# Scan inputs from PSUM, with the parameter products inside the projection stage and the step sizes among the scans

**Profiler page.** The page is one execution under the profiler, slowest core; times in us unless marked ns, Lnnn a source line. Parts: engine busy times, 40 slices in busy tenths (PEclk is TensorE's granted clock), DMA queues, the critical chain, the costliest instruction groups (busy, mean ns, idle before and its releaser), DMA issues. The chain is left out here.

```text
span 1767.8 us, 23594 instructions
## 1 busy us (share of the span) xinstructions
PE 1588.8 (90%) x8286; PEld 1319.9 (75%) x8286; DVE 940.9 (53%) x1648; ACT 731.5 (41%) x1419; POOL 602.1 (34%) x576
## 2 busy tenths in 40 slices
PE   7899999999999697789999999999999998754778
PEld 5678888888888476677778888788878876643557
DVE  7525555555555656448324444444444465647972
ACT  6434444444444343437333333333333434334532
POOL 2234443443344200013224333343333330216951
PEclk9999999999999897789999999999999998856788
DMA  8400110110120263528321102022021207341002
GB/s 291 143 31 18 42 42 14 42 42 12 42 89 0 69 199 126 191 82 292 112 69 37 55 25 68 22 72 57 22 68 42 75 13 242 115 181 65 18 7 76
DMA packets 99950, 141.71 MB, mean 80 GB/s; under 512 B 20512, under 2 KB 64704, under 8 KB 95760
## 3 DMA queue, kind: packets, MB, share of 16 engines
q1 hardware_dynamic: 99856, 140.43, 24.7%
HBM read 118.88 MB, written 29.88 MB: 84 GB/s over the span
## 5 line engine op out<-in xcount | busy, mean ns | idle before, releaser
L67 PE MATMUL x_c_kp<-x_w_hi,x_ct_hi 128*128 128x512 f32 x512 | 210.6, 411 | 9.3 <-POOL x_ct_lo L761 5.9
L67 PE MATMUL x_c_vp<-x_w_hi,x_ct_hi 128*128 128x512 f32 x512 | 211.7, 414 | 2.0 <-ACT x_c_vv L618 2.0
L767 POOL TENSOR_TENSOR x_c_krr<-x_c_kms,minus_half 128x4 f32<-128x4 f32 x128 | 128.9, 1007 | 227.3 <-DVE x_c_kms L676 227.3
L69 PE MATMUL x_c_kp<-x_w_hi,x_ct_lo 128*128 128x512 f32 x512 | 201.7, 394 | 0.0
L68 PE MATMUL x_c_kp<-x_w_lo,x_ct_hi 128*128 128x512 f32 x512 | 201.1, 393 | 0.0
L618 ACT ACTIVATE x_c_vv<-x_c_vp 128x512 f32<-128x512 f32 x128 | 76.6, 598 | 300.4 <-PE x_c_vp L69 300.4
L69 PE MATMUL x_c_vp<-x_w_hi,x_ct_lo 128*128 128x512 f32 x512 | 200.4, 391 | 0.0
L68 PE MATMUL x_c_vp<-x_w_lo,x_ct_hi 128*128 128x512 f32 x512 | 200.2, 391 | 0.0
L761 POOL TENSOR_TENSOR x_ct_lo<-x_ct_raw,x_ct_hi 128x512 fp32r<-128x512 f32 x62 | 79.5, 1282 | 311.5 <-ACT x_ct_hi L604 311.5
L609 ACT ACTIVATE x_c_ksq<-x_c_kp 128x512 f32<-128x512 f32 x128 | 76.6, 599 | 211.0 <-PE x_c_kp L69 211.0
L772 POOL TENSOR_TENSOR x_c_k_lo<-x_c_kT,x_c_k_hi 128x512 fp32r<-128x512 f32 x114 | 146.9, 1288 | 0.0
(11 more groups left out here) (305 smaller groups left out, 3542.0 us busy)
## 6 DMA issues: line engine op xcount, KB each, us to landing
x_ct_raw<-ctxT SPq DMA_DIRECT2D x64, 256.0 KB, 2.8
x_o_raw<-wo SPq DMA_DIRECT2D x64, 256.0 KB, 6.0
x_q_raw<-wq SPq DMA_DIRECT2D x14, 1024.0 KB, 7.3
x_q_raw<-wkv SPq DMA_DIRECT2D x8, 1024.0 KB, 8.0
q_scratch<-x_ocur SPq DMA_DIRECT2D x32, 256.0 KB, 2.6
x_c_qcur<-q_scratch SPq DMA_DIRECT2D x16, 512.0 KB, 4.3
o_scratch<-x_ocur SPq DMA_DIRECT2D x16, 512.0 KB, 3.0
x_o_oraw<-o_scratch SPq DMA_DIRECT2D x32, 256.0 KB, 3.5
```

Source lines behind the costliest of these rows:

```text
L67: pe.matmul(out, a_hi, b_hi, start=first, stop=False)
L69: return pe.matmul(out, a_lo, b_hi, start=False, stop=last)
L767: pool.tensor_tensor(krr[:, j, :], kms[:, j, :], c.minus_half[:, 0:GRP], ALU.pow).then_inc(krr_done, 1)
```

**Old kernel.**

| | before |
|---|---|
| median of 3 runs | 1762.92 us (1761.78 to 1763.50) |
| profiled execution, own time | 1769.59 us |
| its span | 1767.8 us |
| TensorE busy in the span | 1588.8 us (90%) |
| VectorE busy | 940.9 us (53%) |
| ScalarE busy | 731.5 us (41%) |
| POOL busy | 602.1 us (34%) |
| `stage_scan_inputs` and `stage_scan` begin | about 1516 and 1556 us |

**Task.**

```python
proj = hidden_states @ W_in.T                      # 256 tokens (8 x 32), 512 -> 2048
u, gate = jnp.split(proj, 2, axis=-1)              # D = 1024 each
u = silu(causal_conv(u, conv_w, K=4) + conv_b)
ssm_p = u @ Wx.T                                   # -> 32 + 16 + 16
dt, Bm, Cm = jnp.split(ssm_p, [R, R + N], axis=-1) # each with an RMS norm and a weight
delta = softplus(dt @ Wdt.T + dt_bias)
# per time step, state (D, N = 16):
state = exp(delta * A) * state + (delta * u) * B
y = sum_n(state * C) + u * D_param
out = (y * silu(gate)) @ W_out.T
```

**Patch.** The convolution reads the projection in PSUM. ScalarE computes its first tap, with scale and bias, straight into `acc`; VectorE adds the three others. The parameter products come after the sixth of the eight pairs, in PSUM banks of their own, and norm, transposes, copies and the store of B and C belong to the first stage. The small loads are split into those for the convolution, ahead of the weights, and the others, behind them. The SiLU table is preloaded. In `stage_scan` the step-size products go to the banks of `h` and `yp`; the logarithms of the last two pairs stand between the first groups of decays, and the step sizes of pairs 1 to 3 after the first and second scan; POOL makes `du` for them in its loop; VectorE makes one early `x` and not two.

```diff
 @@ stage_scan_inputs, ScalarE
-            for m in range(pairs):
...
-                act.activation(ux[:, m % 2], pj[m % 4][:], ACT.Copy).then_inc(ux_done, 1)
...
+            def tap0(m):
...
+                    last = act.activation(acc[:, m % 2, cols], pj[m % 4][:, cols], ACT.Identity,
+                                          scale=conv_w[:, ch, MK - 1:MK], bias=conv_b[:, ch:ch + 1])
...
             make_hi(1)
+            tap0(0)
+            make_hi(2)
+            tap0(1)
+            activate(0)
+            tap0(2)
+            make_hi(3)
+            activate(1)
+            tap0(3)
+            activate(2)
+            gate(half_pairs)
+            activate(3)
+            gate(half_pairs + 1)
+            act.wait_ge(par_ready, 1)
+            act.activation(sq[:].rearrange("p t n -> p (t n)"), par[:], ACT.Square).then_inc(sq_done, 1)
+            gate(half_pairs + 2)
+            gate(half_pairs + 3)
 @@ VectorE
+            make_lo(dve, 1)
+            dve.wait_ge(conv_in, 16 * len(early_small))
-            dve.wait_ge(small_in, 16 * len(small))
-            make_lo(dve, 1)
...
-                            x3 = ux[:, b, k * TOK:(k + 1) * TOK].rearrange("p (b t) -> p b t", b=B)
+                        x3 = pj[m % 4][:, k * TOK:(k + 1) * TOK].rearrange("p (b t) -> p b t", b=B)
 @@ TensorE
+            for m in range(half_pairs + 2):
+                project(m)
+            pe.wait_ge(u_done, half_pairs)
+            pe.wait_ge(small_in, 16 * len(late_small))
+            for t in range(TT):
+                for k in range(MC):
+                    last = pe.matmul(par[:, t * MSP:(t + 1) * MSP], u[:, k, t * P:(t + 1) * P], wx[:, k, :],
+                                     start=k == 0, stop=k == MC - 1)
+            last.then_inc(par_ready, 1)
+            for m in range(half_pairs + 2, pairs):
+                project(m)
+            pe.wait_ge(n2_done, 1)
...
 @@ SyncE
+            sp.wait_ge(bcT_done, 1)
+            sp.dma_start(bc_dram, bcT[:]).then_inc(bc_out, 16)
 @@ stage_scan
-    EARLY = 2
+    EARLY = 1
-        dl = [dA[m // 2][:, m % 2 * W:(m % 2 + 1) * W] for m in range(MC // 2)]
+        dl = [h[:, 0:W], h[:, W:2 * W], yp[0][:], yp[1][:]]
 @@ ScalarE
+            logs(0)
+            logs(1)
...
                     last.then_inc(dA_done, 1)
+                    if at < 2:
+                        logs(2 + at)
                     if q == 0:
                         act.wait_ge(w_in[k % 2], 16 * (k // 2 + 1))
 @@ POOL
+            def inputs(m):
+                two = slice(2 * m, 2 * m + 2)
+                pool.wait_ge(d_done, m + 1)
+                pool.tensor_tensor(du[:, two, :], delta[:, two, :], u[:, two, :], ALU.mult).then_inc(du_done, 1)
+                pool.wait_ge(du_done, m + 1)
...
+                    if k == 1 and q == 0:
+                        inputs(1)
+                    if k >= 2 and k % 2 == 1 and q == 2 and k < MC - 1:
+                        inputs(k // 2 + 1)
 @@ VectorE
+            for m in range(MC // 2):
+                biased(m)
+            steps(0)
+            early(0)
...
+                    if at == 0:
+                        steps(1)
+                        dve.wait_ge(d_done, 2)
+                    if at == 1:
+                        steps(2)
+                        steps(3)
+                        dve.wait_ge(d_done, MC // 2)
```

More of the change, by code:

```diff
@@ L1405, with stage_scan_inputs @@
 MSP = MR + 2 * MN
-def stage_scan_inputs(c, win_dram, small, conv_w, conv_b, xT_hi, xT_lo, u, sg):
+def stage_scan_inputs(c, win_dram, early_small, late_small, conv_w, conv_b, wx, lnw, dtT, bcT, bc_dram, bc_out, xT_hi, xT_lo,
+                      u, sg):
     nc = c.nc
@@ L1413, in stage_scan_inputs @@
     pairs = MC
+    half_pairs = pairs // 2
     per = COLS // (2 * P)
+    PARTS = MSP // MN
     W = 2 * TOK
@@ L1420, in stage_scan_inputs @@
         wl = sb("mi_wl", [P, groups, DC, COLS], F32R)
-        ux = sb("mi_ux", [P, 2, W])
         acc = sb("mi_acc", [P, 2, W])
+        sq = sb("mp_sq", [P, TT, MSP])
+        ss = sb("mp_ss", [P, TT, PARTS])
+        s2 = sb("mp_s2", [P, TT])
+        ms = sb("mp_ms", [P, TT, PARTS])
+        rr = sb("mp_rr", [P, TT, PARTS])
+        n1 = sb("mp_n1", [P, TT, MSP])
+        n2 = sb("mp_n2", [P, TT, MSP])
         pj = [ps(f"mi_pj{i}", [P, W]) for i in range(4)]
+        par = ps("mp_par", [P, TT * MSP])
+        turn = ps("mp_turn", [MR, 2 * TOK])
         w_in = [sem(f"mi_w_in{i}") for i in range(groups)]
-        hi_done, lo_done, pj_ready, ux_done, conv_done, acc_done, out_done = (
-            sem(f"mi_{x}") for x in ("hi_done", "lo_done", "pj_ready", "ux_done", "conv_done", "acc_done",
-                                     "out_done"))
+        hi_done, lo_done, pj_ready, acc0_done, conv_done, acc_done, u_done, sg_done = (
+            sem(f"mi_{x}") for x in ("hi_done", "lo_done", "pj_ready", "acc0_done", "conv_done", "acc_done", "u_done",
+                                     "sg_done"))
+        (par_ready, sq_done, ss_done, s2_done, s3_done, ms_done, rr_done, n1_done, n2_done, turn_ready, bcT_done,
+         dtT_done) = (sem(f"mp_{x}") for x in (
+             "par_ready", "sq_done", "ss_done", "s2_done", "s3_done", "ms_done", "rr_done", "n1_done", "n2_done",
+             "turn_ready", "bcT_done", "dtT_done"))
         norm = LayerNorm(c, st, "mi", xT_hi, xT_lo)
         first = FirstWeights(c, st, "mi", win_dram[0], raw[:, 0], wh[:, 0], wl[:, 0], hi_done, lo_done)
-        small_in = sem("mi_small_in")
+        conv_in, small_in = sem("mi_conv_in"), sem("mi_small_in")
         block = st.enter_context(nc.Block())
@@ L1435, in _ @@
             first.sync(sp)
+            for dst, src in early_small:
+                sp.dma_start(dst[:], src).then_inc(conv_in, 16)
             for g in range(1, groups):
                 sp.dma_start(raw[:, g], win_dram[g]).then_inc(w_in[g], 16)
-                if g == 1:
-                    for dst, src in small:
-                        sp.dma_start(dst[:], src).then_inc(small_in, 16)
+            for dst, src in late_small:
+                sp.dma_start(dst[:], src).then_inc(small_in, 16)
+            sp.wait_ge(bcT_done, 1)
+            sp.dma_start(bc_dram, bcT[:]).then_inc(bc_out, 16)
+            sp.wait_ge(small_in, 16 * len(late_small))
         @block.scalar
         def _(act):
+            act.preload_act_table_set("silu_and_others")
             first_halves_scalar(act, norm, first)
@@ L1448, in make_hi @@
                 act.activation(wh[:, g], raw[:, g], ACT.Copy).then_inc(hi_done, 1)
+            def tap0(m):
+                act.wait_ge(pj_ready, m + 1)
+                if m == 0:
+                    act.wait_ge(conv_in, 16 * len(early_small))
+                if m >= 2:
+                    act.wait_ge(u_done, m - 1)
+                for k in range(2):
+                    ch, cols = 2 * m + k, slice(k * TOK, (k + 1) * TOK)
+                    last = act.activation(acc[:, m % 2, cols], pj[m % 4][:, cols], ACT.Identity,
+                                          scale=conv_w[:, ch, MK - 1:MK], bias=conv_b[:, ch:ch + 1])
+                last.then_inc(acc0_done, 1)
@@ L1450, in activate @@
             def activate(m):
-                act.wait_ge(conv_done, (2 * MK - 1) * (m + 1))
                 act.wait_ge(acc_done, m + 1)
                 act.activation(u[:, 2 * m:2 * m + 2, :].rearrange("p c n -> p (c n)"), acc[:, m % 2],
-                               ACT.Silu).then_inc(out_done, 1)
-            make_hi(1)
-            for m in range(pairs):
[L1458 to L1466, removed]
-                act.activation(ux[:, m % 2], pj[m % 4][:], ACT.Copy).then_inc(ux_done, 1)
[L1468 to L1471, removed]
+                               ACT.Silu).then_inc(u_done, 1)
@@ new lines, in gate @@
+            def gate(m):
+                act.wait_ge(pj_ready, m + 1)
+                act.activation(sg[:, 2 * m - MC:2 * m - MC + 2, :].rearrange("p c n -> p (c n)"), pj[m % 4][:],
+                               ACT.Silu).then_inc(sg_done, 1)
+            make_hi(1)
+            tap0(0)
[8 more added lines that the diff above has]
+            gate(half_pairs)
@@ L1482, in _ @@
                 make_lo(pool, g)
+            pool.wait_ge(s3_done, 1)
+            pool.tensor_scalar(ms[:], ss[:], 1.0 / MN, 1e-6, ALU.mult, ALU.add).then_inc(ms_done, 1)
+            pool.wait_ge(ms_done, 1)
+            pool.tensor_tensor(rr[:].rearrange("p t n -> p (t n)"), ms[:].rearrange("p t n -> p (t n)"),
+                               c.minus_half[:, 0:TT * PARTS], ALU.pow).then_inc(rr_done, 1)
         @block.vector
@@ L1486, in _ @@
             first_halves_vector(dve, norm, first)
+            make_lo(dve, 1)
+            dve.wait_ge(conv_in, 16 * len(early_small))
             taps = 0
-            dve.wait_ge(small_in, 16 * len(small))
-            make_lo(dve, 1)
-            for m in range(pairs):
+            for m in range(half_pairs):
                 b = m % 2
```

(128 more changed lines are left out.)

**Outcome.** The edit saved 0.69% of the run time.

| | before | after |
|---|---|---|
| median of 4 runs | 1763.21 us (1761.78 to 1766.70) | 1753.01 us (1750.54 to 1755.62) |
| ratio | | 0.9931, 95% interval 0.9914 to 0.9948 |
| profiled execution, own time; span | 1769.59; 1767.8 us | 1751.07; 1749.3 us |
| VectorE busy | 940.9 us | 931.7 us |
| POOL busy | 602.1 us | 608.7 us |

The change made the kernel faster. The medians differ by 10.2 us; the ratio, taken within rounds, says 12.2 us (0.0069 x 1763), with 9.2 to 15.2 as its interval. The two spans differ by more, 18.5 us, but 5.4 us of that lie ahead of the first changed stage, in code that both kernels share. In these traces the end comes 12.8 us earlier by that measure.

What follows compares the result with a forecast made beforehand. The kernel was taken to wait for the first w_out chunk, last in a queue opened by the first read of B. That read 13.9 us earlier, less 3.4 given back, nets 10.5 us: 1752.4 us, range 1748.5 to 1758.

Steps and rivals of the forecast that it cites:

- What binds: Before the second decay, ScalarE idles 18.06 us for the first w_out chunk, last in a queue of about 9.5 MB.
- How much earlier the first read comes: First read of the B rows, opening the queue, at about 1555.2 instead of 1569.16: 13.9 us earlier.
- Two reasons: Input stage: PSUM-fed taps avoid the stall beside POOL (6.85 us for six, 2.6 undisturbed); products follow six pairs at full clock.
- the end of the sixth pair: TensorE in the projection: done with six pairs at about 1543.7, where it idled before.
- The products and the two pairs behind them: TensorE after the sixth pair: products at full clock about 3.2 us, then two pairs at 2.8 each, hiding the norm.
- What is given back: After the chunk lands, step sizes and du products among the scans lose 3.4 us of the 13.9.
- two step sizes between the scans: VectorE in the scan stage: two step-size instructions at 0.68 us each stand between scans, costing 1.4 us.
- one of them held by POOL: One step size between scans may wait for a POOL product with SBUF operands, about 1.2 us on average.
- the `du` products in POOL's loop: Scan stage: two du products in POOL's loop, nearly as busy as VectorE's, cost perhaps 0.8 us.
- The way to slower: PSUM taps still stall (9 us), products run cold (3 more), scans lose 6 not 3.4: 1767 us; slower 0.03.

**Why the prediction was right.**

**The main cause.** In both kernels ScalarE stands idle for the first `w_out` chunk, 18.06 us before and 19.89 after, and that chunk lies behind 9.5 MB in a queue that opens with the first read of the B rows. The change lets this read be issued 15.1 us earlier, counted from the start of the input stage (53.0 and 38.0 us, 15.06 before rounding). The chunk is split 16.1 us earlier (82.5 and 66.5), 3.3 us of that are given back among the scans, and 12.8 us remain in the traces, 12.2 by the ratio of the timed runs. That the queue binds is shown by a run of the kernel before with the first two chunks put ahead of the two large matrices in it: 1751.38 us against 1765.34, with no other edit. That the end follows the first read is shown by a run with the parameter products put back behind the projection: the read came 7.9 us later than in the changed kernel and the end 9.1.

**What binds: right.** The prediction put the limit at the landing of the chunk, and said that the length of the queue stays. Read to split measured 29.5 us before and 28.5 after, and 28.5 to 29.7 in every kernel with that order of transfers.

**How much earlier the first read comes: right mechanism, 13.9 us forecast, 15.1 measured.** Two reasons were given: taps that no longer stand still beside POOL, and parameter products inside the projection. Each was undone alone. With the taps reading an SBUF copy the read came 12.6 us later and the kernel took 1766.28 us against 1765.34 of the kernel before; with the same copies made and not read, the read came only 1.5 us later and the ratio was 0.9934. So in the changed kernel the place of the operand is worth 11.1 us at the read: two holds of about 4.4 us behind POOL, and then a TensorE that had idled 6.45 us and ran the products in 7.09 us at a granted clock of 0.50, instead of 3.68. With products, norm and store put back behind all eight pairs, the read came 7.9 us later and 4.9 us of gain were left. The two parts, 11.1 and 7.9, sum to more than 15.1: they aren't shares of it, since each of them also keeps TensorE busy, and at full clock, up to the products.

**What isn't parted.** With the products put back and all else as changed, the read still came 7.2 us ahead of the kernel before. The taps' place has a part in that. So may the first tap on ScalarE, the small loads (before, the last of them ended an idle time of VectorE of 4.52 us ahead of its low half) and the SiLU table (before, its load of 1.28 us stood between the first taps and the first `u`). No run undid these alone.

The Trainium skill's page "SBUF — State Buffer", section "Who interferes with whom", says that a VectorE instruction with two SBUF inputs contends with a GpSimd instruction that reads SBUF, while one with at most one SBUF input does not (outside the two-port modes). The traces agree for the taps: 2 VectorE instructions in 4.70 us of POOL's work with both inputs in SBUF, 10 with one of them in PSUM. One input in SBUF was not enough of a cure in every case: before, one TENSOR_SCALAR of 128x256 from SBUF to SBUF took 4.25 us beside POOL, where the median of the eight is 0.40. In which mode it ran, no trace shows.

**Where the 1.2 us above the forecast come from.** The forecast took the end of the sixth pair from the trace before, 27.6 us from the start of the input stage. After the change it was 26.1. TensorE's granted clock stood at 0.50, half speed, for the first 6.2 us of the projection in the profiled execution of the kernel before, and for 3.0 us in that of the kernel after, with the same matmuls (windows; the first two rows are of the kernel before, the last two of the one after):

```profile
1523.40:1526.40 3.00, 2.99 (x14) 2.99 (x15) 0.55 (x1) 0.57 (x1) 0.00 (x0) 0.50 1.06 294
1526.40:1529.40 3.00, 3.00 (x16) 3.00 (x16) 0.93 (x1) 1.80 (x2) 0.00 (x0) 0.50 0.97 392
```

```profile
1518.10:1521.10 3.00, 2.98 (x14) 2.98 (x15) 0.57 (x1) 1.57 (x1) 0.00 (x0) 0.50 1.03 421
1521.10:1524.10 3.00, 3.00 (x27) 3.00 (x27) 2.63 (x2) 1.82 (x4) 0.00 (x0) 0.99 0.98 388
```

In 3.2 us at half clock (a matmul each 0.213 us and not 0.120) 1.4 us are lost, by estimate. The products and the two pairs behind them then took 0.3 and 0.4 us more than forecast (3.5 from start to start and 6.0, where 3.2 and 5.6 were said), and the forecast's own terms add up to 1555.0, not 1555.2. It would be wrong, though, to take the 1.4 us off the change's gain. The kernel with only the chunks moved ran the input stage of the kernel before, and there the clock rose after 3.0 us. Its first read still came at 54.0 us, not earlier than the 53.0 of the kernel before. TensorE then waited 1.5 us for low halves of the weights, where the kernel before had no such waits, and that is all the early clock had gained; the 1.0 us beyond it isn't explained:

```profile
1527.69 0.39 PE L67 MATMUL mi_pj<-mi_xT_hi,mi_wh 128*128 128x256 f32 x1 [0.68 <-DVE mi_wl L1476]
...
1534.58 0.39 PE L67 MATMUL mi_pj<-mi_xT_hi,mi_wh 128*128 128x256 f32 x1 [0.86 <-POOL mi_wl L1476]
```

In three traces with the changed input stage the read came at 38.0, 38.3 and 38.5 us. So the step is 14.5 to 16.0 us over all pairs of these traces.

**What is given back: right in sum, 3.4 forecast, 3.3 measured, with the parts wrong.** The forecast was 1.4 for two step sizes between the scans, 1.2 for one of them held by POOL, and 0.8 for the `du` products in POOL's loop. The two step sizes took 3.42 us beside a POOL product of 2.70, so 2.1 us of holding and not 1.2. The `du` products cost nothing that can be seen: with the step sizes put ahead of the scans and POOL's loop left as changed, split to norm took 124.2 us, and 124.5 in the kernel before.

**The way to slower did not come.** It needed the taps held from PSUM input as well; all 24 lasted 0.450 to 0.479 us.

**The total.** Forecast 1752.4, measured 1753.01. The forecast gain was 13.9 - 3.4 = 10.5 us. In the traces it is 15.1 at the read, 1.0 from a queue that was shorter this time, less 3.3, which makes 12.8. By the ratio it is 12.2, with 9.2 to 15.2 as its interval. That the forecast lies within 1 us of the median is in part luck, since the four runs spread over 5 us.

**What to carry to other kernels.**

Look for the wait that ends last in the stage and follow it to its queue. When a transfer binds, what counts is how early the queue's first entry is issued (15.1 us there, 12.8 at the end), and work that is moved about inside the wait counts nothing: a first scan 10.6 us later still lay inside it. Then look at the order within the queue, which here was worth as much as the whole rewrite (1751.38 us against 1765.34, two lines moved). Where VectorE and POOL work at the same time, give VectorE's two-tensor instructions one operand in PSUM, and count instructions in a window, since a held instruction reads as busy. Before a difference in the clock of two traces is subtracted from a gain, look whether the engine would have used the faster clock or waited.

**What was not expected of the hardware.**

- Two holds of 4.4 us took the whole gain, 14.9 us at the end of the trace, with a TensorE that idled 6.45 us behind them and then ran the products at a granted clock of 0.50 (7.09 us and not 3.68).
- The moment at which the granted clock rose to 1.00 after the start of the projection wandered between profiled executions, with the same first matmuls: 3.0, 3.0, 3.8, 4.4, 5.2, 5.3, 5.4 and 6.2 us. Where TensorE paces the stage that alone moves it by up to 1.4 us (an estimate from 3.2 us with a matmul each 0.213 us and not 0.120); in the kernel before, a rise 3.2 us earlier brought no earlier first read (54.0 and 53.0 us). Why it wanders stays open.
